# An audio tower on one core: the rounding step's magnitude on ScalarE, an earlier down-projection, three banks for maxima

## The edit

The rounding adds and subtracts a number whose size follows the magnitude of the value. Before, VectorE made that number by masking the exponent and scaling it (two instructions). After, ScalarE makes |x| times a constant, and VectorE's add and subtract take the larger of that and a floor as their second operand. The routine is cut in two: `quantise_scale`, and `quantise_round`, which waits for ScalarE. Other work of VectorE stands between the two: for the input, the last addition of the chunk before and its statistics; for tile 0, the running products; for tiles 1 to 3, the addition of the down-projection before. `hq_ready` now follows the rounding. On TensorE down-projection 1 stands in front of tile 3's products. The blocks for the maxima use three banks, and the third block of a step stands with the other two, in front of the product with v.

```diff
-            def quantise(dst, src, e, cc, sc, nb, eng_od):
...
-                eng_od.step(V.tensor_tensor(v(dst), v(src), wide(am), ALU.mult))
-                eng_od.step(V.tensor_scalar(e.bitcast(I32), dst.bitcast(I32), 0x7F800000, None, ALU.bitwise_and))
-                eng_od.step(V.tensor_scalar(cc, e, 1.0, 1.5 * 2.0 ** 22, ALU.max, ALU.mult))
-                eng_od.step(V.tensor_tensor(e, dst, cc, ALU.add))
-                eng_od.step(V.tensor_tensor(e, e, cc, ALU.subtract))
-                return V.tensor_tensor(v(dst), v(e), wide(scl), ALU.mult)
+            def quantise_scale(dst, nb):
...
+                V.tensor_tensor(v(dst), v(dst), am.unsqueeze(2).to_broadcast([P, nb, BLK]), ALU.mult).then_inc(s["scaled"], 1)
+            def quantise_round(dst, nb, n):
...
+                dve.wait_ge(s["span_ready"], n)
+                od.step(V.scalar_tensor_tensor(cc, e, FLOOR, dst, ALU.max, ALU.add))
+                od.step(V.scalar_tensor_tensor(cc, e, FLOOR, cc, ALU.max, ALU.subtract))
+                return V.tensor_tensor(v(dst), v(cc), q_s[:, 1, 0:nb].unsqueeze(2).to_broadcast([P, nb, BLK]), ALU.mult)
...
+            def span(n, dst, x):
+                act.wait_ge(s["scaled"], n)
+                A(dst, x, ACT.Abs, scale=SPAN).then_inc(s["span_ready"], 1)
...
@@ VectorE, product
-                ins = quantise(f, f, flat(xe)[:, 0:FI], flat(xc)[:, 0:FI], q_s, FI // BLK, od)
-                if t > 0:
-                    ins = add_down(c, t - 1)
-                ins.then_inc(s["hq_ready"], 1)
+                quantise_scale(f, FI // BLK)
@@ VectorE, step
-                    ins = quantise(flat(xa), flat(xa), flat(xe), flat(xc), q_s, 64, od)
...
+                    quantise_scale(flat(xa), 64)
+                if Y:
+                    od.step(add_down(y, CT - 1))
                     norm_stats("y1", tiles(hy), "var_y1")
+                if X:
+                    quantise_round(flat(xa), 64, PER * i + 1).then_inc(s["xq_ready"], 1)
...
                     running_products(t_c[:, :, :].rearrange("p t (g d) -> p (t g) d", d=HD), y, 0)
+                if X:
+                    round_product(i, 0)
...
                         product(i, t)
+                        add_down(i, t - 1)
+                        round_product(i, t)
@@ ScalarE, step: span at the start of X, tile_span after cosine(0),
@@ in front of silu(2), after hidden(1) and after hidden(2)
...
@@ TensorE, step
                     hidden(1)
+                    down(1)
                     gate_up(3)
-                    down(1)
@@ maxima
-                    V.reduce_max(row_max[:, t, kc:kc + 1], ps[:, 6 + n % 2, :], AX.X).then_inc(s["max_free"], 1)
+                    V.reduce_max(row_max[:, t, kc:kc + 1], ps[:, 5 + n % 3, :], AX.X).then_inc(s["max_free"], 1)
...
                         for_maxima(c + 1, 3 * j)
                         for_maxima(c + 1, 3 * j + 1)
+                        for_maxima(c + 1, 3 * j + 2)
...
                     ins.then_inc(s["p_used"], 1)
-                    if j < MAXG and ahead:
-                        for_maxima(c + 1, 3 * j + 2)
```

More of the change, by code:

```diff
@@ L30 @@
 CT = 4
+PER = CT + 1
 CHUNKS = TILES // CT
@@ L70 @@
 ROUND = 1.5 * 2.0 ** 23
+SPAN = 2.0 ** 22 * (1 - 2.0 ** -18)
+FLOOR = 2.0 ** 22 + 64
 TWO_PI_HI = 6.28125
@@ L299, in tower @@
         w1p_zeroed wT_ps wT_free w1p_hi w1p_ready xq_ready xqT_ps xqT_ready gu_ready silu_ready gu_used
-        hq_ready hqT_ps hqT_ready dn_ready pool_order tc_free turns_ready y1_normed red_ready cos_ready
+        scaled span_ready hq_ready hqT_ps hqT_ready dn_ready pool_order tc_free turns_ready y1_normed red_ready cos_ready
         qc_ready qcT_ps qcT_ready rel_ps rel_ready w2_ready
@@ L748, in circuit_steps, with tile_span @@
                 return cosine, relu
+            def span(n, dst, x):
+                act.wait_ge(s["scaled"], n)
+                A(dst, x, ACT.Abs, scale=SPAN).then_inc(s["span_ready"], 1)
+            def tile_span(c, t):
+                span(PER * c + t + 2, xe[:, :, :].rearrange("p a b -> p (a b)")[:, 0:FI], f_t[t % 2][:, :])
             def gate_exponentials(n):
@@ L770, in step @@
                 if X:
+                    span(PER * i + 1, xe[:, :, :], xa[:, :, :])
                     act.wait_ge(s["xqT_ps"], i + 1)
@@ L788, in step @@
                     cosine(0)
+                if X:
+                    tile_span(i, 0)
                 if Z:
@@ L801, in step @@
                 if X:
+                    tile_span(i, 1)
                     silu(2)
@@ L807, in step @@
                     hidden(1)
+                    tile_span(i, 2)
                     silu(3)
                     hidden(2)
+                    tile_span(i, 3)
                 if Y:
@@ L953, in _ @@
             stage_end(dve, 1)
-            def quantise(dst, src, e, cc, sc, nb, eng_od):
+            def quantise_scale(dst, nb):
                 v = lambda t: t.rearrange("p (b k) -> p b k", k=BLK)
[L962 to L967, removed]
-                eng_od.step(V.tensor_tensor(v(dst), v(src), wide(am), ALU.mult))
-                eng_od.step(V.tensor_scalar(e.bitcast(I32), dst.bitcast(I32), 0x7F800000, None, ALU.bitwise_and))
-                eng_od.step(V.tensor_scalar(cc, e, 1.0, 1.5 * 2.0 ** 22, ALU.max, ALU.mult))
-                eng_od.step(V.tensor_tensor(e, dst, cc, ALU.add))
-                eng_od.step(V.tensor_tensor(e, e, cc, ALU.subtract))
-                return V.tensor_tensor(v(dst), v(e), wide(scl), ALU.mult)
-            dve.sem_inc(s["max_free"], 2)
+                am, scl, rec = (q_s[:, a, 0:nb] for a in range(3))
+                od.step(V.tensor_reduce(am, v(dst), AX.X, ALU.max, apply_absolute_value=True))
+                V.tensor_scalar(scl, am, -1.0 / 6, -1e-12, ALU.mult, ALU.min)
+                od.step(V.tensor_scalar(rec, am, (1.0 + 2.0 ** -22) / 6, 1e-12, ALU.mult, ALU.max))
+                od.step(V.reciprocal(am, rec))
+                V.tensor_tensor(v(dst), v(dst), am.unsqueeze(2).to_broadcast([P, nb, BLK]), ALU.mult).then_inc(s["scaled"], 1)
+            def quantise_round(dst, nb, n):
+                v = lambda t: t.rearrange("p (b k) -> p b k", k=BLK)
+                e, cc = flat(xe)[:, 0:nb * BLK], flat(xc)[:, 0:nb * BLK]
+                dve.wait_ge(s["span_ready"], n)
+                od.step(V.scalar_tensor_tensor(cc, e, FLOOR, dst, ALU.max, ALU.add))
+                od.step(V.scalar_tensor_tensor(cc, e, FLOOR, cc, ALU.max, ALU.subtract))
+                return V.tensor_tensor(v(dst), v(cc), q_s[:, 1, 0:nb].unsqueeze(2).to_broadcast([P, nb, BLK]), ALU.mult)
+            dve.sem_inc(s["max_free"], 3)
             def maxima(c, g):
@@ L983, in maxima @@
                     dve.wait_ge(s["max_scores"], c * 3 * MAXG + n + 1)
-                    V.reduce_max(row_max[:, t, kc:kc + 1], ps[:, 6 + n % 2, :], AX.X).then_inc(s["max_free"], 1)
+                    V.reduce_max(row_max[:, t, kc:kc + 1], ps[:, 5 + n % 3, :], AX.X).then_inc(s["max_free"], 1)
             def negate_maxima(c):
-                dve.wait_ge(s["max_free"], (c + 1) * 3 * MAXG + 2)
+                dve.wait_ge(s["max_free"], (c + 1) * 3 * MAXG + 3)
                 od.step(V.tensor_reduce(neg_max[:, :], row_max[:, :, :], AX.X, ALU.max, negate=True))
@@ L1070, in product, with round_product @@
                 dve.wait_ge(s["gu_used"], n + 2)
-                ins = quantise(f, f, flat(xe)[:, 0:FI], flat(xc)[:, 0:FI], q_s, FI // BLK, od)
-                if t > 0:
-                    ins = add_down(c, t - 1)
-                ins.then_inc(s["hq_ready"], 1)
+                quantise_scale(f, FI // BLK)
+            def round_product(c, t):
+                quantise_round(f_t[t % 2][:, :], FI // BLK, PER * c + t + 2).then_inc(s["hq_ready"], 1)
             def add_down(c, t):
@@ L1208, in step @@
                     od.step(normalise("x", tiles(xa), tiles(hx), "rstd_x", i + 1))
-                    ins = quantise(flat(xa), flat(xa), flat(xe), flat(xc), q_s, 64, od)
-                    if not Y:
-                        ins.then_inc(s["xq_ready"], 1)
+                    quantise_scale(flat(xa), 64)
                 if Y:
[L1214 to L1219, removed]
+                    od.step(add_down(y, CT - 1))
                     norm_stats("y1", tiles(hy), "var_y1")
+                if X:
+                    quantise_round(flat(xa), 64, PER * i + 1).then_inc(s["xq_ready"], 1)
                 if Z:
@@ L1287, in _ @@
             with dve.Fori(2, CHUNKS - 1) as i:
-                od.enter(i - 2, 70)
+                od.enter(i - 2, 56)
                 step(i, True, True, True)
@@ L1432, in for_maxima @@
                 pe.wait_ge(s["max_free"], c * 3 * MAXG + n + 1)
-                M(ps[:, 6 + n % 2, :], q_st[0:KS, t * P:(t + 1) * P], kT[0:KS, kc * CW:(kc + 1) * CW],
+                M(ps[:, 5 + n % 3, :], q_st[0:KS, t * P:(t + 1) * P], kT[0:KS, kc * CW:(kc + 1) * CW],
                   start=True, stop=True).then_inc(s["max_scores"], 1)
```

(2 more changed lines are left out.)

## The program it belongs to

```python
h = _L0_tok_ref(x)                                     # attention inside segments
h = h + _L0_attn_ref(_layernorm(h), Wq, bq, Wk, bk, Wv, bv)   # one head of 16 over all tokens
h = h + _L0_ffn_ref(_layernorm(h), w_gate, w_up, w_down)      # inner width 704
h = h + _L1_attn_ref(_layernorm(h), ...)               # products of cosines, ReLU network
h = h + _L1_ffn_ref(_layernorm(h), ...)                # 8 experts, 4 per token

def fp4_quant_dequant(x):                              # on both inputs of each fp4_linear
    xb = x.reshape(shape[:-1] + (shape[-1] // 16, 16))
    scale = jnp.max(jnp.abs(xb), axis=-1, keepdims=True) / 6.0
    scale = jnp.maximum(scale, jnp.float32(1e-12))
    xn = xb / scale
    idx = jnp.searchsorted(_MID, jnp.abs(xn))          # grid 0, .5, 1, 1.5, 2, 3, 4, 6
    return (_GRID[idx] * jnp.sign(xn) * scale).reshape(shape)

gate = fp4_linear(x, w_gate); y = fp4_linear(x, w_up)
h = jax.nn.silu(gate) * y
return fp4_linear(h, w_down)
```

## The kernel as it stood

| | before |
|---|---|
| median of 3 runs | 1803.65 us |
| the profiled execution's own time | 1802.19 us |
| its span in the trace | 1800.3 us |
| TensorE matmuls busy | 1571.6 us (87%) |
| VectorE busy | 1278.0 us (71%) |
| ScalarE busy | 597.5 us (33%) |
| first maxima, 103 to 123 us: TensorE / VectorE busy, granted clock | 16.54 / 15.64 us of 20, 0.50 |
| attention, 178 to 203 us: TensorE / VectorE busy, granted clock | 24.16 / 17.08 us of 25, 1.00 |
| third stage, 632 to 712 us: TensorE / VectorE / ScalarE busy, granted clock | 63.87 / 67.04 / 21.70 us of 80, 0.87 |

### One profiled run, no edit

The page is one execution under the profiler, slowest core; times in us unless marked ns, Lnnn a source line. Parts: engine busy times, 40 slices in busy tenths (PEclk is TensorE's granted clock), DMA queues, the critical chain, the costliest instruction groups (busy, mean ns, idle before and its releaser), DMA issues.

```text
span 1800.3 us, 21338 instructions
## 1 busy us (share of the span) xinstructions
PE 1571.6 (87%) x6854; PEld 1142.0 (63%) x6854; DVE 1278.0 (71%) x2407; ACT 597.5 (33%) x861; POOL 531.5 (30%) x498
## 2 busy tenths in 40 slices
PE   5779999677786968666699999999999999999998
PEld 4633333344554636454588878888888788887887
DVE  5545764778888887873655777777777777777776
ACT  2313454321323132231211343433334333444332
POOL 1001122000001010016573234444444444444432
PEclk9756999788898979887699999999999999999999
DMA  3310000100000000000111444554445544455544
GB/s 112 123 36 0 0 0 1 50 1 1 12 1 12 0 12 0 12 12 5 51 56 46 134 115 126 147 139 139 123 116 147 141 139 131 109 144 144 136 127 104
DMA packets 53232, 130.80 MB, mean 73 GB/s; under 512 B 18626, under 2 KB 36930, under 8 KB 48628
## 3 DMA queue, kind: packets, MB, share of 16 engines
q1 hardware_dynamic: 26308, 96.94, 14.6%
q0 software_dynamic: 26880, 33.31, 11.2%
HBM read 104.76 MB, written 28.08 MB: 74 GB/s over the span
## 4 chain that ended last, share of the span: by engine, by line
PE 53%; DVE 29%; issue 12%; ACT 4%; POOL 2%; DVEq 1%; POOLq 0%; ACTq 0%
PE ps L326 9%; PE ps L328 8%; PE ps L327 8%; DVE w_lo L1306 5%; PE ps L1562 5%; PE ps L1482 4%; PE ps L1524 4%; DVE prod_t L1339 4%; PE ps L1433 3%; DVE w L1306 3%; PE ps L1375 3%; PE ps L1539 3%; DVE hid_hi L1341 2%; PE ps L1705 2%; DVE u_lo L1352 2%
## 5 line engine op out<-in xcount | busy, mean ns | idle before, releaser
L326 PE MATMUL ps<-u_hi,w_hi 128*128 128x512 f32 (+1 forms) x814 | 329.0, 404 | 15.9 <-DVE w L1306 13.4
L636 POOL DMA_INDIRECT acc<-e_rows,scatter_ids x124 | 211.1, 1702 | 395.2 <-DVE e_rows L1326 366.9
L327 PE MATMUL ps<-u_lo,w_hi 128*128 128x512 f32 (+1 forms) x814 | 322.9, 397 | 0.0
L328 PE MATMUL ps<-u_hi,w_lo 128*128 128x512 f32 (+1 forms) x814 | 322.7, 396 | 0.0
L1705 PE MATMUL ps<-w,hid_hi 128*128 128x512 f32 x888 | 299.8, 394 | 0.0
L837 ACT ACTIVATE act_t<-ps 128x512 f32<-128x512 f32 x222 | 132.1, 595 | 374.6 <-PE ps L328 374.6
L1339 DVE TENSOR_TENSOR prod_t<-act_t,ps 128x512 f32<-128x512 f32 x222 | 152.0, 685 | 136.7 <-ACT act_t L837 135.6
L1707 PE MATMUL ps<-w,hid_lo 128*128 128x256 f32 x740 | 208.7, 282 | 0.0
L326 PEld LDWEIGHTS ps<-u_hi,w_hi 128*128 128x128 f32 x814 | 153.6, 189 | 63.8 <-issue 26.6
L1705 PEld LDWEIGHTS ps<-w,hid_hi 128*128 128x128 f32 x888 | 164.6, 188 | 36.4
L328 PEld LDWEIGHTS ps<-u_hi,w_lo 128*128 128x128 f32 x814 | 153.7, 189 | 37.2
(11 more groups left out here) (260 smaller groups left out, 2302.0 us busy)
## 6 DMA issues: line engine op xcount, KB each, us to landing
raw_w<-e_w SPq DMA_DIRECT2D x32, 1416.0 KB, 6.0
raw_w<-e_w SPq DMA_DIRECT2D x32, 768.0 KB, 7.5
xT<-x_cols SPq DMA_DIRECT2D x6, 512.0 KB, 5.4
h<-x_rows SPq DMA_DIRECT2D x6, 512.0 KB, 6.1
u_dram<-x SPq DMA_DIRECT2D x6, 512.0 KB, 2.9
acc<-h SPq DMA_DIRECT2D x6, 512.0 KB, 2.8
out<-acc SPq DMA_DIRECT2D x5, 512.0 KB, 6.8
x_rows_g<-u_dram,gather_ids POOLq DMA_INDIRECT x124, 2.8
```

The costliest lines, as they stand in the source:

```text
L326: nc.tensor.matmul(outp, st_hi, mv_hi, start=start, stop=False)
L327: nc.tensor.matmul(outp, st_hi, mv_lo, start=False, stop=False)
L328: return nc.tensor.matmul(outp, st_lo, mv_hi, start=False, stop=stop)
L636: nc.gpsimd.indirect_dma_start(acc, bass.IndirectOffsetOnAxis(ap=scatter_ids[:, n:n + 1], axis=0), e_rows[:, t, :], None, compute_op=ALU.a ...
```

## A guess before measuring

The exchange of maxima banks between TensorE and VectorE was taken to bound attention, and TensorE the third stage's middle steps. 22 us gained less 4 lost made 18 us faster, 1785 us, range 1771 to 1798.

## Timing with the edit

New time over old: 0.9973, so close to no change.

The changed kernel took 1796.88 us (median of 8, 1793.99 to 1804.59) against 1803.1 us before: ratio 0.9973, 95% interval 0.9960 to 0.9986. It is about 6 us faster by the medians, 5 by the ratio; 18 were forecast, and the range ended at 1798. The profiled execution took 1795.79 us.

A forecast was written before the change was run, and what follows sets the result against it.

The forecast's parts named there:

- 22 us of gain for the attention stage: Second stage: a third bank for the maxima removes waits between TensorE and VectorE; 3.4, 17 and 2 us, about 22 gained.
- 4 us of net loss for the third stage: Third stage: VectorE's savings mostly lost in waits, down-projection 1 waiting for its copy, step 1 slower; net 4 us lost.
- The opening stretch: Start of the attention stage: a third bank removes 0.28 us of idling after each of twelve pairs of reductions, 3.4 us.
- The eight steps at the low clock: Attention loop: the eight steps run at the low clock may give 2 us.
- The step of the attention loop: Attention loop at full clock: a step falls from 2.69 to 2.15 us, 0.54 us over 32 steps, 17 us.
- VectorE's saving lies off the path: Middle steps of the third stage: what VectorE saves ahead of its 4.09 us wait for TensorE is lost.
- Tile 0's saving: Third stage, where VectorE leads: running products then wait for the cosine, so at most 1 us a step is gained.
- The pause of down-projection 1: Third stage on TensorE: down-projection 1, moved earlier, waits for its copy, some 0.9 us a step.
- Step 1 loses 4 us: Third stage, step 1: the input's rounding moves behind down-projection 3 and 2.5 us of statistics; transposes slip by 4 us.
- The strongest way to a slower kernel: Third stage: moved rounding delays transposes in all six steps, 26 us against 20 gained, 1810 us; slower by over 0.3%: 0.05.

## Looking back

### Why the prediction was right in its signs and wrong in its sum

**The main cause.** The kernel became faster only by the third bank for the maxima, with the third block moved up to the other two. With that alone it took 1787.44 us, 15.5 us less than before. The other two parts, the magnitude on ScalarE with the split rounding and the earlier down-projection, give 9.4 us back, which leaves the measured 1796.88 us against 1803.1. The two terms that failed most: the prediction had 22 us of gain for the attention stage, which gave 17.3 in the profile, and 4 us of net loss for the third stage, which lost 7.7 there, as the earlier down-projection costs more than its pause.

**The opening stretch, 3.4 us forecast: held.** Two banks let VectorE pause 0.28 us after each pair of reductions; with three it ran all 24 without a pause. From the first reduction to the negated maxima the stretch went from 19.10 to 14.89 us, 4.2 us. The eight steps at the low clock, forecast at 2 us, gave 1.8 (38.6 to 36.8 us from one set of negated maxima to the next). But not step by step: such a step lasted 4.29 us before and 4.28 after. The 1.8 us came at the end, where the last block no longer stands behind a product with v.

**The step of the attention loop: the mis-sized term.** The prediction took TensorE's nine matmuls as 2.1 us and a step as 2.15, a gain of 0.54 us in each of 32 steps, 17 us. The step measured 2.35 us, a gain of 0.34, 11 us. TensorE had no wait in it: two scores took 0.58 us, three blocks for maxima 0.79 and four instructions with v 0.98. VectorE idled 0.47 us, so the bound had moved from the exchange of banks to TensorE. The Trainium skill, "TensorE: Matmul & The Clock Gate", section "Wait — 56ns, not 53.3ns?", gives 215.7 ns from start to start for 512 columns at the full clock, an estimate of 1.94 us for nine; this trace shows 2.35, 0.41 more: 0.15, 0.14 and 0.12 in the three groups. The Trainium skill, "Perfetto Trace Analysis", section "Matmul Optimizations", asks for all eight PSUM banks to be used; the bank that was free in this loop, with the block's new place, was worth 15.5 us. Over the whole second stage 22 us were forecast and 17.3 measured.

**VectorE's saving lies off the path: held.** The prediction said that what VectorE saves ahead of its 4.09 us wait for TensorE is lost. With the magnitude on ScalarE, down-projection 1 in its old place and the addition back behind the rounding, VectorE worked 62.4 us in a step instead of 68.0, and the step took 80.66 us instead of 80.75; the kernel gained no more than with the banks alone (ratios to the kernel before 0.9932 and 0.9918). The saved time went into other waits of VectorE, 23.4 us of them over the stage for the magnitude itself. Tile 0's saving, forecast at most 1 us a step, came to 0.25 us at most in the steps with all three parts: from `t_c` to `qcT` 37.57 us before and 37.54 to 37.80 after, and in the last such step 37.39 and 37.14.

**The pause of down-projection 1, 0.9 us a step: the pause came, its cost was mis-sized.** The pause is there, 0.90 us. What failed is the claim that the earlier place costs just that, and with it the net of 4 us for the third stage. The stage lost 7.7 us in the profile; by the medians all that goes beyond the banks costs 9.4. Putting down-projection 1 in front of tile 3's products, with the old rounding, costs 8.4 us by itself (1795.88 against 1787.44; the profiled third stages are 525.6 and 515.8 us). The clock has a part in it: in the second of two pauses of 0.86 and 0.90 us TensorE's granted clock fell to 0.50 in some steps. In one step down-projection 1 then took 5.79 us instead of 2.95 and tile 3's products 6.92 instead of 4.99, and the step 86.2 us instead of 80.7. With two unused products in the pause no such fall was seen, and the outlying steps of 86.2 and 82.9 us became 81.5 and 81.8; in the first of these the longer pause before, 6.40 us, was the same, and down-projection 1 took 3.05 us instead of 5.79. The Trainium skill, "TensorE: Matmul & The Clock Gate", section "What's actually happening", says that the throttled state is the default and activity releases it, at 1.2 and 2.4 GHz; the two levels of the granted clock here, 0.50 and 1.00, agree. But the medians moved less than the steps: 2.4 us with the change as a whole, with overlapping intervals, and nothing in the kernel with the old rounding (ratios 0.9959 and 0.9960).

The steps show what else the order costs. Tile 2's products take 5.97 to 7.14 us by how long the low clock lasts in them. In the old order tile 3's products, a little later, wait for VectorE anyway, which hid that: steps of 80.75, 80.74 and 80.97 us for 5.97, 6.55 and 7.14. With down-projection 1 in front of them nothing hides it: 81.00, 81.23, 81.97 and 82.07 us for 5.99, 6.22, 6.99 and 7.06. At the same clock the order costs 0.25 us a step. How the 8.4 us divide in the executions without a profile isn't settled.

**Step 1 loses 4 us: wrong.** The prediction let the input's rounding slip by 4 us behind down-projection 3 and the statistics. It did move behind them, but the transposes behind it came only 1.4 us later in the step (57.0 us behind its start instead of 55.6): down-projection 3 itself ended 2.4 us earlier (50.5 instead of 53.0). And step 1 became 2.0 us shorter, so the two steps together lost nothing. The circuit's transposes came 1.8 us earlier in it: tile 0's products took 6.40 us instead of 6.94, and from tile 0's product to the end of the running products VectorE took 9.0 us instead of 10.2. So here, unlike in the middle steps, the cheaper rounding of tile 0 gave 1.2 us.

**Left out: the addition inside the rounding.** The prediction counted the wait for ScalarE and not what else was put between the halves. The addition there waits for the down-projection of the tile before. With down-projection 1 in its old place that wait was 5.36 us in step 0, which took 65.6 us instead of 57.5, and the kernel took 1794.0 us, 8.9 less than the kernel before. With the addition behind the rounding as well, step 0 took 60.8 us and the kernel 11.7 us less than before; the intervals of the two ratios overlap (0.9931 to 0.9959 and 0.9920 to 0.9945), but the profiled third stages, 522.6 and 519.3 us, differ the same way. So the early down-projection mends a wait that the split rounding makes (step 0: 59.0 us), and costs at least as much elsewhere: with both the kernel is at 1796.88 us, 6.2 less than before.

**The strongest way to a slower kernel, 1810 us by transposes delayed in all six steps: did not come.** They were not delayed in the middle steps. VectorE's wait ahead of `t_c`, 4.09 us before, was still 1.11 to 1.28 us, so the moved rounding fitted into it.

### What to carry to other kernels

A further buffer in a loop where two engines wait for each other in turn is worth the sum of both waits only until one engine runs without a gap: add up that engine's real starts from a trace. Busy time taken from an engine counts only where it ends last; here 5.6 us a step bought nothing. Before a product is moved up in TensorE's order, ask what stood in its place to cover the copy that it waits for, and whether a wait there hid a slow stretch ahead of it, and look at the granted clock behind any new pause.

### What was not expected of the hardware

Pauses of under a microsecond can cost the clock. TensorE idled 0.86 us, worked for 1.7 us, and in the pause of 0.90 us that followed the granted clock went to 0.50 (window 500.50 to 510.50 us); with that pause filled it stayed at 1.00 there. The nearest longer pause, 6.40 us, had ended 7.6 us before the 0.86 us began, and the clock was back at 1.00 in between. It did not fall in every step: the step after had the same two short pauses and kept its down-projection 1 at 3.05 us. Nor are both needed: with down-projection 1 in its old place and the addition behind the rounding, tile 3's products took 6.69 us in step 1 behind the pause of 0.85 us alone, where they otherwise take 4.99. What sets the steps apart isn't shown.

A stage with the same code also differs from one profile to the next. The first reduction of the second stage came at 104.16 us before and at 104.30 to 107.64 us in the six experiments, behind a first stage that none of them touches; it stood at 106.89 in the kernel after. Between 25 and 50 us the granted clock was 0.93 before and 0.84 after, and the DMA engines moved 113 and 85 GB/s; which comes first isn't shown. So 3 us of a profile's difference can come from a stage that wasn't changed, and stages are compared by their own lengths.
